# Transposing the adjacency, the context and the normalised rows with DMA instead of TensorE, and a reordered projection stage

**Trace summary.** The page is one execution under the profiler, slowest core; times in us unless marked ns, Lnnn a source line. Parts: engine busy times, 40 slices in busy tenths (PEclk is TensorE's granted clock), DMA queues, the critical chain, the costliest instruction groups (busy, mean ns, idle before and its releaser), DMA issues.

```text
span 2271.4 us, 28721 instructions
## 1 busy us (share of the span) xinstructions
PE 2199.8 (97%) x11272; PEld 1055.5 (46%) x11272; DVE 1348.4 (59%) x1596; ACT 808.9 (36%) x960; POOL 145.3 (6%) x111
## 2 busy tenths in 40 slices
PE   8888999999999999999999999998988999999999
PEld 4444444444444444444444444444444455555554
DVE  5988765665655656656556566547665544454452
ACT  3658433233232232332332323325544222222222
POOL 0332000000000000000000000004441000000000
PEclk9999999999999999999999999999999999999999
DMA  6856545435345344354453453544322444444451
GB/s 232 282 195 250 124 122 119 131 86 142 104 102 148 83 112 137 83 134 115 98 150 85 108 142 83 125 139 150 123 84 75 176 185 162 161 185 155 168 185 66
DMA packets 332907, 312.57 MB, mean 138 GB/s; under 512 B 272192, under 2 KB 272192, under 8 KB 324160
## 3 DMA queue, kind: packets, MB, share of 16 engines
q1 hardware_dynamic: 332864, 311.99, 45.5%
HBM read 209.20 MB, written 35.65 MB: 108 GB/s over the span
## 4 chain that ended last, share of the span: by engine, by line
PE 62%; issue 26%; DVE 8%; ACT 2%; DMA 1%; POOL 1%; DVEq 0%; ACTq 0%; POOLq 0%; SPq 0%
PE ps L704 28%; PE ps L724 27%; PE ps L758 4%; PE ps L597 1%; DMA q_scr<-work_region 1%; PE ps L604 1%; DVE work_region L1169 1%; DVE key_region L1269 1%; POOL work_region L549 1%; PE ps L748 1%; DVE value_region L1274 1%; DVE work_region L1414 0%; DVE work_region L1289 0%; DVE rmax L1291 0%; DVE stats L1137 0%
## 5 line engine op out<-in xcount | busy, mean ns | idle before, releaser
L724 PE MATMUL ps<-key_region,work_region 128*128 128x512 f16 x3072 | 669.6, 379 | 5.0 <-DVE work_region L1324 4.3
L704 PE MATMUL ps<-value_region,work_region 128*128 128x512 f16 x3072 | 668.3, 379 | 0.8 <-DVE work_region L1353 0.8
L724 PEld LDWEIGHTS ps<-key_region,work_region 128*128 128x128 f16 x3072 | 300.3, 98 | 367.1 <-DVE work_region L1324 5.8
L704 PEld LDWEIGHTS ps<-value_region,work_region 128*128 128x128 f16 x3072 | 300.5, 98 | 363.5 <-DVE work_region L1353 1.3
L826 PE MATMUL ps<-key_region,work_region 128*128 128x512 f16 x2048 | 462.7, 379 | 0.0
L999 ACT ACTIVATE work_region<-work_region 128x1024 f32<-128x1024 f32 x128 | 135.2, 1057 | 650.2 <-DVE work_region L1324 645.4
L1295 DVE TENSOR_TENSOR work_region<-work_region 128x1024 f16<-128x1024 f32 x128 | 156.8, 1225 | 253.2 <-ACT work_region L1019 253.2
L1324 DVE SCALAR_TENSOR_TENSOR work_region<-ps,r_s,work_region 128x512 f32<-128x512 f32 x256 | 190.8, 747 | 179.4 <-PE ps L724 178.9
L826 PEld LDWEIGHTS ps<-key_region,work_region 128*128 128x128 bf16 x2048 | 195.1, 98 | 211.7
L1088 ACT COPY work_region<-ps 128x1024 bf16<-128x1024 bf16 x128 | 129.5, 1012 | 367.3 <-PE ps L818 367.3
L1007 ACT ACTIVATE work_region<-work_region,nbias,sc 128x1024 f32<-128x1024 f32 x128 | 158.5, 1238 | 129.5 <-DVE nbias L1344 128.8
(11 more groups left out here) (137 smaller groups left out, 1272.2 us busy)
## 6 DMA issues: line engine op xcount, KB each, us to landing
work_region<-in_adj_dram SPq DMA_DIRECT2D x64, 2048.0 KB, 8.4
work_region<-in_L_gnn_value_dram SPq DMA_DIRECT2D x16, 1024.0 KB, 5.3
work_region<-in_x_dram SPq DMA_DIRECT2D x12, 1024.0 KB, 7.1
value_region<-in_L_gnn_key_dram SPq DMA_DIRECT2D x8, 1024.0 KB, 9.6
q_scr<-work_region SPq DMA_DIRECT2D x8, 1024.0 KB, 5.2
work_region<-q_scr SPq DMA_DIRECT2D x32, 256.0 KB, 8.0
o_scr<-work_region SPq DMA_DIRECT2D x32, 256.0 KB, 8.2
work_region<-o_scr SPq DMA_DIRECT2D x8, 1024.0 KB, 5.6
```

Of the source, the lines that this page charges most:

```text
L704: last = pe.matmul(bank(6), pT[m][:, lh * (SC // P) + k, :], VV[:, (SC // P) * m + k, rh, :], start=(m == 0 and k == 0 and i == 0), stop=( ...
L724: last = pe.matmul(bank(n % 4), qT[s[1]][:, lh, a, :], KT[:, rh, a, n * D:(n + 1) * D], start=(i == 0), stop=(i == 3 * DB - 1))
```

**Timings so far.**

| what | value |
|---|---|
| time, median of 3 runs | 2279.21 us (2269.61 to 2279.56) |
| the profiled execution's own time | 2273.15 us |
| its span | 2271.4 us |
| TensorE matmuls busy (PE) | 2199.8 us, 97% |
| TensorE weight loads (PEld) | 1055.5 us, 46% |
| VectorE (DVE) | 1348.4 us, 59% |
| ScalarE (ACT) | 808.9 us, 36% |
| GpSimd (POOL) | 145.3 us, 6% |
| packets of the DMA queue, share of 16 engines | 45.5% |

**Task.**

```python
def attention(query, key, value, adj, Wq, bq, Wk, bk, Wv, bv, Wm, bm):
    q = query @ Wq.T + bq;  k = key @ Wk.T + bk;  v = value @ Wv.T + bv
    s = (q @ k.T) / sqrt(4096) * adj
    s = where(abs(s) < 1e-5, -1e9, s)
    return (softmax(s, -1) @ v) @ Wm.T + bm

h = maximum(layernorm(x), 0)                      # x: 4096 x 512, adj: 4096 x 4096, all float32
x = x + attention(h, key, value, adj, ...)        # weights 512 x 512
h = maximum(layernorm(x), 0)
x = x + adj @ (h @ weight) + bias
```

**Modification.** The three transposes on TensorE (of the adjacency tile, of the split context, of the split normalised rows) and ScalarE's copies out of PSUM become DMA transposes from one on-chip buffer to another, issued by SyncE: one of 128x4096 16-bit values for each adjacency tile, and two of that size for each projection group. The turned adjacency now has four whole-tile buffers, the turned context and normalised rows two each. On TensorE the support product of a group comes two groups after its projection, and the projection loops are unrolled. The first projections stand ahead of the wait for the last context tile, and the first convolution tile waits for the support in four-tile pieces.

```diff
-        aT = view(R, 48, 4, BF16).rearrange("p (b t n) -> p b t n", b=2, t=8)
+        aT = view(VR, 32, 32, BF16).rearrange("p (b t n) -> p b t n", b=4, t=NT)
...
 # SyncE
+            def turn_context(g):
+                sp.wait_ge(o_hi, g + 1)
+                sp.wait_ge(o_lo, g + 1)
+                if g >= 2:
+                    sp.wait_ge(proj_full, GT * (g - 1))
+                sp.dma_start_transpose(oT[g % 2].rearrange("p h s a n -> p (h s a) n"),
+                                       ohl.rearrange("p h s d -> p (h s d)")).then_inc(o_turned[g % 2], 16)
+
+            def turn_h2(g):
+                sp.wait_ge(h2_hi, g + 1)
+                sp.wait_ge(h2_lo, g + 1)
+                if g >= 2:
+                    sp.wait_ge(support_full, GT * (g - 1))
+                sp.dma_start_transpose(h2T[g % 2].rearrange("p h s a n -> p (h s a) n"),
+                                       h2hl.rearrange("p h s d -> p (h s d)")).then_inc(h2_turned[g % 2], 16)
...
+            for g in range(NG):
+                if g + 1 < NG:
+                    turn_context(g + 1)
+                if g + 2 < NG:
+                    load_context(g + 2)
+                if g == NG - 1:
+                    sp.wait_ge(proj_full, NT)
+                    sp.dma_start(tt[1], adj[rows(1), :]).then_inc(adj5_in[1], 16)
+                store_x1(g)
+                turn_h2(g)
+                if g + 2 < NG:
+                    load_x(g + 2)
+                if g == NG - 2:
+                    sp.wait_ge(o_hi, NG)
+                    sp.wait_ge(o_lo, NG)
+                    sp.dma_start(tt[0], adj[rows(0), :]).then_inc(adj5_in[0], 16)
...
-            with sp.Fori(1, NT // 2) as j:
-                for b in range(2):
-                    t = 2 * j + b
-                    sp.wait_ge(adj_rounded, t - 1)
-                    sp.wait_ge(adj_compared, t - 1)
-                    sp.dma_start(tt[b], adj[rows(t), :]).then_inc(adj5_in[b], 16)
-                    store_out(t - 2, b)
-                    sp.dma_start(x1_in[b], x1_scr[rows(t), :]).then_inc(x1_loaded[b], 16)
+            def turn_adj(t):
+                sp.wait_ge(adj_rounded, t + 1)
+                if t >= 4:
+                    sp.wait_ge(conv_full, t - 3)
+                sp.dma_start_transpose(aT[:, t % 4], a_bf[:, t % 2, :]).then_inc(adj_turned[t % 2], 16)
+            for t in range(NT):
+                turn_adj(t)
+                if t + 2 < NT:
+                    sp.wait_ge(adj_compared, t + 1)
+                    sp.dma_start(tt[t % 2], adj[rows(t + 2), :]).then_inc(adj5_in[t % 2], 16)
+                if t >= 2:
+                    store_out(t - 2, t % 2)
+                    sp.dma_start(x1_in[t % 2], x1_scr[rows(t), :]).then_inc(x1_loaded[t % 2], 16)
...
 # TensorE
-                project(0)
-                project(1)
-                turn_o(0)
-                project(2)
-                turn_o(1)
-                project(3)
-                turn_o(2)
-                support(0)
-                turn_o(3)
-                support(1)
-                turn_h2(0)
-                support(2)
-                turn_h2(1)
-                support(3)
-                turn_h2(2)
-                turn_h2(3)
-            projection_steps(pe, projection_step)
...
+            pe.wait_ge(w2_back, 16)
+            pe.wait_ge(scores_scaled, CH * NT)
+            project(0)
+            project(1)
+            pe.wait_ge(w1_back, 16)
+            pe.wait_ge(context_made, NT)
+            for g in range(NG):
+                if g + 2 < NG:
+                    project(g + 2)
+                support(g)
...
-                for g in range(4):
-                    if g + 1 < 4:
-                        adj_transposes(t, b, g + 1)
-                    elif not last_tile:
-                        adj_transposes(t + 1, 1 - b, 0)
-                    last = conv_products(t, b, g)
+                pe.wait_ge(adj_turned[b % 2], 16 * (2 * k + b // 2) + 16)
+                for m in range(NT):
+                    if isinstance(t, int) and t == 0 and m % GT == 0:
+                        pe.wait_ge(support_hi, m + GT)
+                        pe.wait_ge(support_lo, m + GT)
+                    for h in range(2):
+                        last = pe.matmul(bank(b % 2), aT[:, b, m, :], SUP[:, m, h, :],
+                                         start=(m == 0 and h == 0), stop=(m == NT - 1 and h == 1))
...
 # VectorE, the projection of one group
+            def projection_step(k):
+                if k + 1 < NG:
+                    lower_context(k + 1)
+                if k < NG:
+                    group_moments(k)
+                    normalise2(k)
+                if k >= 2:
+                    support_lower(k - 2, 0)
+                if k < NG:
+                    lower_h2(k)
+                if k >= 2:
+                    for s in range(1, GT):
+                        support_lower(k - 2, s)
```

More of the change, by code:

```diff
@@ L140, in program @@
         w2p = view(R, 16, 8, F16).rearrange("p (a h d) -> p a h d", a=DB, h=2)
-        w1p = view(R, 24, 8, F16).rearrange("p (a h d) -> p a h d", a=DB, h=2)
-        oT = view(R, 32, 8, F16).rearrange("p (s h a n) -> p s h a n", s=GT, h=2, a=DB)
+        w1p = view(R, 56, 8, F16).rearrange("p (a h d) -> p a h d", a=DB, h=2)
+        oT = [view(R, 32 + 8 * n, 8, F16).rearrange("p (h s a n) -> p h s a n", s=GT, h=2, a=DB) for n in range(2)]
         ohl = view(R, 48, 8, F16).rearrange("p (h s d) -> p h s d", h=2, s=GT)
@@ L146, in program @@
         h2hl = view(VR, 16, 8, F16).rearrange("p (h s d) -> p h s d", h=2, s=GT)
-        h2T = view(VR, 24, 8, F16).rearrange("p (s h a n) -> p s h a n", s=GT, h=2, a=DB)
+        h2T = [view(VR, kb, 8, F16).rearrange("p (h s a n) -> p h s a n", s=GT, h=2, a=DB) for kb in (24, 56)]
         SUP = view(KR, 0, 64, F16).rearrange("p (t h d) -> p t h d", h=2, d=D)
-        aT = view(R, 48, 4, BF16).rearrange("p (b t n) -> p b t n", b=2, t=8)
+        aT = view(VR, 32, 32, BF16).rearrange("p (b t n) -> p b t n", b=4, t=NT)
         a_bf = view(R, 32, 16, BF16).rearrange("p (b m) -> p b m", b=2)
-        unequal = view(R, 52, 8, BF16)
+        unequal = view(R, 48, 8, BF16)
         x1_in = [view(R, 68 + 2 * n, 2, F32) for n in range(2)]
@@ L228, in program @@
         sum_made, inverse_made, abs_made = sem("sum_made"), sem("inverse_made"), sem("abs_made")
[L230 to L234, removed]
+        w2_back, w1_back, b1_in = sem("w2_back"), sem("w1_back"), sem("b1_in")
+        o_loaded, x4_loaded = sem("o_loaded"), [sem(f"x4_loaded{b}") for b in range(2)]
+        o_turned, h2_turned = [[sem(f"{n}_turned{b}") for b in range(2)] for n in ("o", "h2")]
+        o_hi, o_lo, proj_full, xb_made, x1_made = [sem(s) for s in ("o_hi", "o_lo", "proj_full", "xb_made", "x1_made")]
+        var4_made, std4_made, xn4_made, h2_hi, h2_lo = [sem(s) for s in (
+            "var4_made", "std4_made", "xn4_made", "h2_hi", "h2_lo")]
         support_full, support_hi, support_lo = sem("support_full"), sem("support_hi"), sem("support_lo")
@@ L239, in program @@
         x1_loaded = [sem(f"x1_loaded{b}") for b in range(2)]
-        adj_rounded, adj_compared, aT_made, aT_evacuated, conv_full, out_made = [sem(s) for s in (
-            "adj_rounded", "adj_compared", "aT_made", "aT_evacuated", "conv_full", "out_made")]
+        adj_rounded, adj_compared, conv_full, out_made = [sem(s) for s in (
+            "adj_rounded", "adj_compared", "conv_full", "out_made")]
+        adj_turned = [sem(f"adj_turned{b}") for b in range(2)]
         out_stored = [sem(f"out_stored{b}") for b in range(2)]
@@ L312, in group_end @@
             step(None, None, (last, 1))
[L314 to L329, removed]
         @block.sync
@@ L451, in _ @@
             sp.wait_ge(w2_stored, 16)
[L452 to L455, removed]
+            sp.dma_start(w2p.rearrange("p a h d -> p (a h d)"), w2_scr).then_inc(w2_back, 16)
+            sp.dma_start(b1_b, b1.rearrange("(a d) -> a d", a=1).to_broadcast([P, D])).then_inc(b1_in, 16)
+            for b in range(2):
+                sp.wait_ge(p_turned[b], turned_count(NT - 1, HC - 2 + b))
+            turn_context(0)
             store_context(NT - 2)
@@ L458, in _ @@
             sp.wait_ge(context_quarter, HC * NT)
-            sp.dma_start(xs[1], group_rows(x, 1)).then_inc(x4_loaded[1], 16)
+            load_x(1)
+            sp.wait_ge(w1_stored, 16)
+            sp.dma_start(w1p.rearrange("p a h d -> p (a h d)"), w1_scr).then_inc(w1_back, 16)
             store_context(NT - 1)
             sp.wait_ge(context_stored, 16 * NT)
[L462 to L467, removed]
-            def store_x1(g):
-                sp.wait_ge(x1b_made, GT * g + GT)
-                sp.dma_start(group_rows(x1_scr, g), x1b).then_inc(x1b_stored, 16)
[L472 to L476, removed]
-                for b in range(2):
[L478 to L491, removed]
+            for g in range(NG):
[14 more added lines that the diff above has]
```

(218 more changed lines are left out.)

122 lines of the change are left out of this document (20 added, 102 removed).

**Predicted.** TensorE was taken to bound both changed stages, convolution and projection: 2279 - 58 (convolution) - 32 (projection) = 2189 us, plus a few for DMA crowding, gave 2195 us, range 2165 to 2245.

**Effect.** The edit saved 2.8% of the run time.

The kernel takes 2213.79 us (median of 4 runs, 2210.17 to 2218.59) where the kernel before, timed beside it, takes 2279.39 us: ratio 0.9724, 95% interval 0.969 to 0.9757. The profiled execution took 2218.59 us, the slowest of the four; its span is 2216.8 us, 54.6 less than the span of the kernel before, while the medians differ by 65.6 us.

What follows compares the result with a forecast made beforehand.

Steps and rivals of the forecast that it cites:

- TensorE bounds the convolution, and 1.8 us a tile, 58 us in all, go with the turns: Convolution: without turns a TensorE tile falls from 15.6 us to 13.8 us of products, saving 58 us over 32 tiles.
- The DMA keeps up, with 12.9 of 13.8 us a tile: Convolution: 7.1 us of loads and stores plus a 5.8 us turn fill 12.9 us, under TensorE's 13.8 us a tile.
- the few microseconds put aside for crowding: Whole kernel: a few us added for DMA crowding, taking the forecast from 2189 to 2195 us.
- A turn issued some 3 us after a tile's end has 11 us to land, and 8.8 us is enough: Convolution: after VectorE's rounding a turn has some 11 us to land; twice a half-sized turn's 4.4 us is 8.8 us.
- the feared turn of 14.5 us: Convolution rival: competing with the adjacency load, the turn lands after 14.5 us, tiles take 17.5 us, kernel about 2308; slower, chance 0.08.
- The projection falls from 29 to 24 or 25 us a group and saves 30 to 35 us: Projection: VectorE's 19 us and its chain through ScalarE and the turn settle a group at 24 to 25 us, over eight groups.
- the projection's term of 32 us: Projection: the saving entered in the sum, 32 us, from an estimate of some 30 to 35 us over eight groups.

**Why the prediction was right in direction and where it missed.**

The main cause of the outcome is the convolution: with the transposes off TensorE a tile takes 13.8 us instead of 15.6, and the stage 442.3 us instead of 498.5. With the adjacency's transposes alone put back on TensorE and everything else left changed, the kernel took 2274.9 us against 2273.75 for the kernel before (ratio 1.0007, 0.9997 to 1.0016): the whole gain goes with them.

- *TensorE bounds the convolution, and 1.8 us a tile, 58 us in all, go with the turns.* Right: 56.2 us by the stage bounds. The matmul's price, taken from the attention (0.216 us), held to the digit.
- *The DMA keeps up, with 12.9 of 13.8 us a tile.* Right: the queue's packets took 93.2% of the engines, which is 12.9 of 13.8 us. The prices, a turn from the attention and the loads from the old convolution, added up without a loss to crowding; the few microseconds put aside for crowding were not needed there. The rule of the Trainium skill, in "Advanced Engine Details and Errata", section "X-Bar Transpose (TRN2)", is that transpose DMAs are as fast as regular ones. The trace does not agree: 12.9 us less the 7.1 us that a tile's other traffic took in the kernel before leave 5.8 us of packet time for a turn of 1 MB, where 2.6 MB of loads and stores take 7.1 us, so a turn costs about twice as much a byte.
- *A turn issued some 3 us after a tile's end has 11 us to land, and 8.8 us is enough.* Right, with a margin that was larger: it landed in 6.7 us (median; 8.4 at most), and the feared turn of 14.5 us did not come.
- *The projection falls from 29 to 24 or 25 us a group and saves 30 to 35 us.* This is the step that failed. The stage shortened by 12.4 us in the trace, and in the timed comparison with the convolution put back by nothing. The forecast added up VectorE's work and let a chain of unnamed length settle the rest; it did not follow the order in which GpSimd and SyncE run their parts. VectorE's work, put at an unchanged 19 us a group, fell to 14.5 (42.7 of 80 us), but VectorE did not set the pace. A group took 27.1 us, and that is the sum of a loop: 4.9 us in which the turn of the normalised rows holds SyncE, 6.1 until x has landed, 4.9 of GpSimd's bias for the next group, 5.0 of its sum for this one, 1.9 of normalising, 1.9 and 2.3 of splitting, with small gaps. GpSimd was idle most of the stage and is at its centre, because the next group's bias stands ahead of this group's sum in its order. The change itself put it there: in the kernel before, the sum came first.

Three single edits show the loop. They were timed beside runs of the kernel before of 2273.75 us, so their differences from the kernel after are taken from the ratios to the kernel before. With GpSimd's two operations exchanged, which restores the order of the kernel before, the kernel took 2175.7 us, 36 us less than the kernel after (ratio 0.9567 against 0.9724), and a group 20.7 us, TensorE's products without a gap; the stage took 184.9 us in the trace, 49.0 less than before the change, more than the 30 to 35 forecast. With the load of x issued ahead of the turn, it took 2185.1 us, 25 us less, and a group 22.0: the loop shorter by the 4.9 us of the turn. With the context's turn issued half a group earlier, the wait that the profile showed on TensorE fell from 37.2 to 10.4 us, and nothing was gained: the later groups kept 27.7 us, and the kernel took 2231.6 us, 20 us more, most of it because the first group waited for a context that was not loaded yet.

The time still fell inside the range, since the larger term, the convolution, was sound; the projection's term of 32 us was too large by 20 us by the trace and by all of it by the timed comparison.

What stays open: the attention ended 11.7 us later in the profile after than in the one before, and 6.3 us later with the convolution's turns put back. Of the 11.7 us, 8.7 are there by 400 us, where TensorE's granted clock was lower (0.90 against 0.95 in the first 200 us), in a stretch whose work on TensorE is the same. The kernel before started a given attention product at 394.1 us and the kernel after at 402.8; its four edits, which leave that stretch as it is but for one small matrix more that GpSimd makes in one of them, started it at 396.0 to 399.7. So single executions of the same work differ there by some 7 us, and whether the change costs a few more ahead of the projection is not shown. The first comparison gave 65.6 us by the medians, 9 more than the convolution's 56.2 in the trace; whether the projection gave part of these 9 or they are such a spread stays open too.

**What to carry to other kernels.**

When a transpose leaves the engine that sets the end for the DMA queue, add up the queue a tile at a time from rows with the same kinds of transfer, and check the landing against the moment of issue; that part could be forecast to within a few microseconds.
For a stage with several engines in a ring, write down each engine's own order and go once around from an operation to the same one of the next group: where no engine's own work is longer, as here, that sum is the time of a group, and an engine that is mostly idle can close the ring.
The wait that the bounding engine shows names what arrived last there, not what sets the pace. The Trainium skill, in "Perfetto Trace Analysis", section "Optimization Strategy", says to look for the gaps on the engine in question, find what it waits for, and make that dependency start sooner or complete faster. Here the context's turn, started sooner, gained nothing (the gap of 37.2 us became one of 45.4 on VectorE); the 36 us were found where the releaser was followed back, once around, until the chain returned to itself.

**What the runs showed of the hardware.**

In the projection of the changed kernel a DMA transpose occupied the engine that issues it far longer than a plain transfer did: 4.8 to 9.3 us for the normalised rows, where issuing the 1 MB load beside it took 0.53 us. What stands behind it in that engine's order waits; issuing the load of x ahead of it was worth 25 us here.

After an idle gap of 6.62 us in the projection TensorE ran its next products at the lower level of its clock (1.2 GHz): the granted clock was 0.50 from 1639.6 to 1644.3 us, the first weight loads stood 0.43 us apart, twice the 0.216 of full speed, and the 48 products took 12.87 us instead of 10.52. With GpSimd's order mended the gaps were gone, and from 1600 us on they took 10.52 us each time.

```profile
1639.66 12.87 PE L737 MATMUL ps<-work_region 128*128 128x512 f16 x48 [6.62 <-DMA work_region<-work_region]
```

With GpSimd's order mended, from 1600 to 1690 us, TensorE has no gap and the DMA engines' share is 1.05: the packets' times add up to more than the span of the 16 engines, so they overlap, and they still arrive in time.

VectorE's normalising was slower while GpSimd worked beside it. In the kernel before, four tiles of 128x512 took 5.84 us when GpSimd added the bias in the same microseconds (from 1645.06 us), and 1.92 us in the last group, where GpSimd had nothing left to add. In the kernel after, where GpSimd has finished before, they took 1.91. These 3.9 us are nearly all by which VectorE's work a group fell.

```profile
1729.79 1.92 DVE L1414 TENSOR_SCALAR value_region<-value_region,mv,rs 128x512 f32<-128x512 f32 x4
```
